# The first layer of a two-layer kernel: who asks for the first inputs, and the order of its first two steps

## The chip, the cores and the metric

The kernel runs on one NeuronCore of a Trainium2 chip. The metric is the device time of one execution in microseconds (us). Engines are named as in the profile: PE is TensorE (matrix products), PEld its weight loads, DVE is VectorE, ACT is ScalarE, POOL is GpSimd, SP is SyncE, which does nothing but issue transfers. A name with a q (ACTq, SPq) is an engine's queue side: the issuing of a transfer or a control instruction.

## The reference, cut to what matters

The inputs are eight items of 128 tokens x 512 channels. The program has two layers; the change touches only the first.

```python
# layer 0
c     = einsum('bij,bkj->bik', x, weight[adapter_ids])        # "condition": 512x512 weights picked per item
y     = c @ W_base.T + b_base                                 # "base"
z     = c @ lora_A[active].T                                  # 16 experts x rank 8
alpha = softmax(log(prior + EPS) + c @ router_W.T + router_b) # over the active experts
x1    = x + y + sum_e alpha_e * SCALING * (z_e @ lora_B_e.T)
# layer 1
q, k, v from x1; RMS norm; rotary angles pos * inv_freq -> cos, sin
attention over a paged cache and the new keys; output product; Hadamard, fp8 rounding, last product
```

## The kernel before, in words

The program has two blocks, one after the other, and every engine arrives at the end of the first before any goes on. The first block (`first_layer`, lines 233 to 861) computes layer 0 and writes x1, transposed, to DRAM, with tables of cosines and sines and the masks. The second (attention and last layer) takes the rest of the time. Its work isn't touched.

In the first block each engine runs a list of steps, step -1 (SP only), 0, 1, ... 9. An item enters at step i and leaves PE at step i+2. In step s PE handles these things, by name in the code:

- the condition product of item s (line 448): 16 fp32 products of 128x128x128, two records each in the trace, so 32 records; it reads `xt` (the input, transposed, 256 KB) and `wc` (the picked weights, 1 MB), which are double buffers: the transfer for item s+2 is issued when the product of item s is done (`next_condition`, lines 357 to 364, semaphore `c_done`);
- the base product of item s-1 (`base_product`, through `split3`, lines 160 to 162): 24 products over 328 columns, in two halves (`z_put`: the adapter and router columns, `y_put`: the rest); operands are split in a high and a low part (`w0_hi`, `w0_lo`, `ct_hi`, `ct_lo`), since the product runs on rounded fp32;
- the adapter work of item s-2: a transpose of `zs` (line 435, the tile `zt_bank`), the product with `lora_b` (line 459), and after the base product four transposes of `x1` (line 464).

What feeds PE:

- ACT makes `w0_hi` of the base weights, four pieces (line 516, records `w_hi<-front`, as `w0` lives in the tile `front`); then in each step `ct_hi` of the condition result (line 571), `w_hi` of a chunk of the next layer's weights `raw` (line 574), `Exp` for the router (`router_exp`, line 523) and `zst` (line 530). In step 1 it also computes `Sin` twice (lines 565 and 567). A change of function needs a table load (`ACT_TABLE_LOAD`).
- DVE first computes small things, then the angles (lines 720 to 736, in the tile `attn`), then `w0_lo` for three of the four pieces (line 758; POOL makes the first, line 631). In each step: `base_sum` of item s-2 (line 767), `first_sum` (line 778, the x1 of item s-2), `ct_lo` (`condition_lo`, line 785), then a chain from the router's logits to `zs` of item s-1 (lines 797 to 811), and the low part of the transposed x1 (line 836). In step 0 it also clamps the angles and makes the factors of the rotary tables (`angles_in_range`, lines 741 to 748), in step 1 the masks (line 846).
- POOL, in each step: `w_lo` of the raw chunk (line 638), the rotary table of item s-1 (line 651, four operations), the bias addition on `xn` of item s-1 (line 659, semaphore `xb_out`, which `base_sum` waits for), and `x1b` of item s-2 (line 678).
- SP issues all inputs in the order of its own list. In step -1: `xt` 0, `wc` 0, two halves of `w0`, `xt` 1, `wc` 1, then `lora_b`, `page_i`, `seq_i`; then two `raw` chunks, `xn` 0, the biases; and when the first condition product is done, `xt` 2 and `wc` 2. ACT issues the small rows, the integers and the ids at its start (lines 506 to 508), ahead of any computation.

Each engine works strictly in the order of its list. Step 1 is an exception to the usual order of PE, ACT and DVE: there PE does the base product of item 0 first and the condition product of item 1 after it; DVE makes `ct_lo` of item 1 after `zs` of item 0 (`base_first`); ACT does `router_exp` and the two `Sin` before `ct_hi` of item 1.

Of the kernel before, what the change touches and what calls it, by code (L numbers as in the profile page):

```python
# [18 lines left out]
ALU = mybir.AluOpType  # L19
# [131 lines left out]
def flat(ap):  # L151

    return ap.rearrange("o p n -> (o p) n")
# [79 lines left out]
def first_layer(nc, sem_ctx, s_spare, t, shared, scratch):  # L233
# [6 lines left out]
    with ctx:  # L240
# [99 lines left out]
        def _(sp):  # L340
            def body(st):
                p, q = st.parity(), st.parity(-1)
                if st.fixed and st.value == -1:

                    _, adapters = nc.values_load_multi_w_load_instructions(
                        t["ids"][0:1, B * NPP:B * NPP + 2], engines=[sp.engine], min_val=0, max_val=ADAPTERS - 1)
                    for u in two:
                        sp.dma_start(xt[u][:, :], flat(t["xt"][u:u + 1])).then_inc(s_xt[u], 16)
                        sp.dma_start(wc[u][:, :], flat(t["adapter_w"][bass.ds(adapters[u], 1)])).then_inc(s_wc[u], 16)
                        if u == 0:  # L350
                            for j in two:
                                sp.dma_start(w0[:, 2 * j:2 * j + 2, :], t["w0"][:, 2 * j:2 * j + 2, :]).then_inc(s_w0[j], 16)
                    sp.dma_start(lora_b[:, :], t["lora_b"]).then_inc(s_lora, 16)
                    sp.dma_start(page_i[:, :], t["page_of_row"]).then_inc(s_pages, 16)
                    sp.dma_start(seq_i[:, :], t["seq"]).then_inc(s_seq, 16)
# [50 lines left out]
        def _(pe):  # L406
# [6 lines left out]
            def body(st):  # L413
# [22 lines left out]

                if st.fixed and st.value == 1:
                    base_product()
                if st.has(-2, B) and not (st.fixed and st.value == 2):
# [43 lines left out]
                elif st.has(-2, B):  # L483
                    adapter_product()
                if st.has(-1, B) and not last_base and not (st.fixed and st.value == 1):
                    base_product()
# [18 lines left out]
        def _(act):  # L505
            act.dma_start(small[:, :], t["small_rows"].partition_broadcast(128)).then_inc(s_rows, 16)
            act.dma_start(ints[:, :], t["ints"].partition_broadcast(128)).then_inc(s_rows, 16)
            act.dma_start(shared.ids[:, :], t["ids"]).then_inc(s_ids, 16)
            for s in shared.by_engine["act"]:
                act.sem_inc(s, 1)  # L510
# [7 lines left out]
            def body(st):  # L518
# [40 lines left out]
                if st.fixed and st.value == B + 1:  # L559
                    table_stores()  # L560
                    stores()
                if st.fixed and st.value == 1:
                    router_exp()
                    act.wait_ge(s_sin, 1)
                    nc.scalar.activation(sin[:, :, :], angle[:, :, :], ACT.Sin).then_inc(s_sin, 1)
                    act.wait_ge(s_sin, 3)
                    nc.scalar.activation(cos[:, :, :], turns[:, :, :], ACT.Sin).then_inc(s_sin, 1)
# [7 lines left out]
                if not (st.fixed and st.value == B + 1):  # L575
                    table_stores()
                if st.has(-1, B) and not (st.fixed and st.value in (1, B)):
                    router_exp()
# [33 lines left out]
        def _(pool):  # L612
# [20 lines left out]
            def body(st):  # L633
                p = st.parity()
                if st.has(0, AHEAD):
# [3 lines left out]
                                            ALU.subtract).then_inc(ev["w_lo_a"], 1)  # L639
                if st.has(-1, B):  # L640

                    if st.fixed and st.value == 1:
                        pool.wait_ge(s_sin, 4)
                        pool.wait_ge(s_factor, 1)
                    if not st.fixed or st.value >= 3:
                        pool.wait_ge(s_tab[st.parity(-3)], st.loads(-3))
                    b = st.number(lambda v: v - 1)
                    table = rope[st.parity(-1)][:, :].rearrange("p (k j m n) -> p k j m n", k=2, j=2, m=2)
                    for j, wave in enumerate((cos, sin)):
                        for k in two:  # L650
                            last = nc.gpsimd.tensor_tensor(table[:, k, j], factor[:, k, j],
                                                           wave[:, bass.ds(b, 1), :].to_broadcast([128, 2, half]), ALU.mult)
                    last.then_inc(ev["rope_out"], 1)
                if st.has(-1, B):
                    if st.fixed and st.value == 1:
                        pool.wait_ge(s_wide, 16)
                    q = st.parity(-1)
                    pool.wait_ge(s_xn[q], st.loads(-1))
                    nc.gpsimd.tensor_tensor(xn[q][:, :], xn[q][:, :], bias0, ALU.add).then_inc(ev["xb_out"], 1)
                if st.fixed and st.value == B:  # L660
# [31 lines left out]
        def _(dve):  # L692
# [25 lines left out]
            def angles():  # L718
# [10 lines left out]
                for part in TWO_PI_PARTS[1:]:  # L729
                    chain(nc.vector.scalar_tensor_tensor(out=cos[:, :, :], in0=turns[:, :, :], scalar=-part,  # L730
                                                         in1=cos[:, :, :], op0=ALU.mult, op1=ALU.add))

                chain(nc.vector.tensor_scalar(turns[:, :, :], angle[:, :, :], 0.5 / PI, ROUND_INT, ALU.mult, ALU.add))
                chain(nc.vector.tensor_scalar(turns[:, :, :], turns[:, :, :], -ROUND_INT, None, ALU.add))
# [4 lines left out]
            def angles_in_range():  # L739

                nc.vector.tensor_scalar(angle[:, :, :], angle[:, :, :], PI_IN, -PI_IN, ALU.min, ALU.max).then_inc(s_sin, 1)
                chain(nc.vector.tensor_scalar(turns[:, :, :], cos[:, :, :], PI / 2, PI_IN, ALU.add, ALU.min))
                nc.vector.tensor_scalar(turns[:, :, :], turns[:, :, :], -PI_IN, None, ALU.max).then_inc(s_sin, 1)

                for k, scale in ((0, SCALE), (1, 1.0)):
                    w1, w2 = (norm_w[:, k * D + lo:k * D + lo + half] for lo in (0, half))
                    for j, (w, sign) in enumerate(((w1, 1.0), (w2, 1.0), (w2, -1.0), (w1, 1.0))):
                        last = nc.vector.tensor_scalar(factor[:, k, j // 2, j % 2, :], w, sign * scale, None, ALU.mult)
                last.then_inc(s_factor, 1)
# [5 lines left out]
            for c in range(1, CH):  # L755
                dve.wait_ge(s_w0_hi, c + 1)
                at = slice(c * L0COLS, (c + 1) * L0COLS)
                nc.vector.tensor_tensor(w0_lo[:, at], w0[:, c, :], w0_hi[:, at].bitcast(F32), ALU.subtract).then_inc(s_w0_lo, 1)

            def body(st):  # L760
# [26 lines left out]

                base_first = st.fixed and st.value == 1
                if st.has(0, B) and not base_first:
                    condition_lo()  # L790
                if st.fixed and st.value == 0:
                    angles_in_range()
                if st.has(-1, B):
# [21 lines left out]
                                                   op0=ALU.mult, op1=ALU.mult).then_inc(ev["zs_out"], 1)  # L815
                if base_first:
                    condition_lo()
                if last_base:
# [19 lines left out]
                if st.fixed and st.value == B + 1:  # L838

                    dve.wait_ge(ev["kn_hi"], step_done(0))  # L840
                    nc.vector.tensor_tensor(shared.kt_lo[:, L:KEYS], shared.ring[0][:, 0:S], shared.kt_hi[:, L:KEYS].bitcast(F32),
                                            ALU.subtract).then_inc(ev["kn_lo"], 1)
                if st.fixed and st.value == 1:
                    dve.wait_ge(s_seq, 16)
# [872 lines left out]
```

## Time and profile before

| | |
|---|---|
| median of 3 runs | 1229.84 us (1228.51, 1229.84, 1230.2) |
| the profiled execution | 1232.45 us |
| its span in the profile | 1230.6 us |
| granted TensorE clock, mean | 0.993 of full speed |
| PE / DVE / ACT / POOL busy | 97% / 80% / 60% / 77% of the span |
| first block | from 0 to about 96 us |
| DMA | 155.24 MB, mean 126 GB/s; 285 GB/s in the first 96 us |

The profile is one execution. Its times are in us from the start of the span. "Idle before, releaser" is the time for which an engine did nothing ahead of an instruction, and what ended it. Matmul records overlap, as each is longer than the distance to the next.

### The profile page before, as it was taken

Reading aid. Unit: us, or ns where it says so; the run is one execution under the profiler, and the core shown is the slowest. Engines: PE = TensorE matmul, PEld = TensorE weight load, DVE = VectorE, ACT = ScalarE, POOL = GpSimd, SP = SyncE. Lnnn points to the kernel's source line nnn. Section 1 sums busy time; section 2 is a strip of 40 time slices with the busy share of each in tenths; the row PEclk is TensorE's granted clock in tenths of the full one; section 3 lists DMA queues with packets and bytes.
Section 4 is the critical chain, followed back from the end, with each engine's and each line's share of the span. In section 5 each row is a group of like instructions: output and inputs, shape, how many; then the busy total and the mean of one; then the engine's idle time right before and its main releaser. Section 6 shows DMA issues by size and latency. Waiting matters only on the chain.

```text
span 1230.6 us, 30310 instructions
## 1 busy us (share of the span) xinstructions
PE 1193.2 (97%) x7096; PEld 1043.9 (85%) x7096; DVE 978.7 (80%) x2200; ACT 743.2 (60%) x1994; POOL 951.1 (77%) x1115
## 2 busy tenths in 40 slices
PE   5998999999999999999999999999999999999887
PEld 5986888888888888888888888888888888888765
DVE  6547888888888888888788888888888888888557
ACT  4226666666666666666666666666666666666422
POOL 2877888888888888888888888888788888788425
PEclk9999999999999999999999999999999999999889
DMA  7966444434444444444434444444444444442002
GB/s 298 328 227 216 126 120 117 116 103 125 123 121 116 117 106 121 123 121 124 109 104 122 123 121 122 113 105 119 125 120 123 117 104 115 124 120 63 26 18 103
DMA packets 203658, 155.24 MB, mean 126 GB/s; under 512 B 157161, under 2 KB 157290, under 8 KB 202610
## 3 DMA queue, kind: packets, MB, share of 16 engines
q1 hardware_dynamic: 191968, 130.35, 37.7%
q0 software_dynamic: 8192, 16.79, 4.7%
q10 hardware_dynamic: 3474, 7.81, 1.6%
q8 instruction: 10, 0.16, 0.1%
q14 instruction: 14, 0.11, 0.0%
HBM read 144.35 MB, written 10.51 MB: 126 GB/s over the span
## 4 chain that ended last, share of the span: by engine, by line
PE 86%; DVE 2%; POOL 1%; issue 1%; ACT 1%; DMA 1%; SPq 0%; POOLq 0%; DVEq 0%; ACTq 0%
PE slot L1073 17%; PE ring_pair L1042 11%; PE slot L160 7%; PE slot L162 7%; PE slot L161 7%; PE o_bank L160 6%; PE o_bank L161 6%; PE o_bank L162 6%; PE wo_bank L160 5%; PE wo_bank L162 5%; PE wo_bank L161 5%; PE ring_pair L1116 2%; PE slot L1149 1%; DMA x1ts<-x1t_scratch 1%; PE ring_pair L1003 1%
## 5 line engine op out<-in xcount | busy, mean ns | idle before, releaser
L186 POOL DMA_INDIRECT vraw<-in_v_rows,rows x256 | 252.6, 987 | 115.9 <-issue 61.7
L1198 ACT CAST pt_hi<-ring_pair 128x512 fp32r<-128x512 f32 x320 | 187.4, 587 | 190.2 <-PE ring_pair L1042 189.2
L1377 POOL TENSOR_SCALAR prob<-prob,rsum 128x640 f32<-128x640 f32 x256 | 228.9, 912 | 55.2 <-DVE rsum L1491 55.1
L1264 ACT ACTIVATE prob<-score,nbias,rms 128x640 f32<-128x640 f32 x256 | 236.3, 923 | 42.1 <-DVE nbias L1485 41.7
L1413 DVE TENSOR_TENSOR pt_lo<-ring_pair,pt_hi 128x512 fp32r<-128x512 f32 x320 | 218.8, 684 | 45.1 <-ACT pt_hi L1198 44.9
L1481 DVE CUSTOM_DVE_ANT_0 score<-slot,mask 128x640 f32<-128x640 f32 x256 | 208.1, 813 | 1.6 <-ACT prob L1264 1.1
L1042 PE MATMUL ring_pair<-ident,prob 128*128 128x128 f32 x1280 | 191.3, 272 | 0.6 <-POOL prob L1377 0.6
L1042 PEld LDWEIGHTS ring_pair<-ident,prob 128*128 128x128 f32 x1280 | 156.8, 141 | 35.8 <-POOL prob L1377 1.0
L160 PE MATMUL slot<-w_hi,x1ts 128*128 (+1 forms) x512 | 178.8, 349 | 1.9 <-DMA x1ts<-x1t_scratch 1.9
L162 PE MATMUL slot<-w_hi,x1ts 128*128 (+1 forms) x512 | 173.3, 339 | 0.0
L161 PE MATMUL slot<-w_lo,x1ts 128*128 (+1 forms) x512 | 173.3, 338 | 0.0
L1073 PE MATMUL slot<-kt_hi,ct_hi 128*128 128x320 f32 x512 | 137.5, 349 | 2.8 <-ACT front L1245 1.4
L160 PE MATMUL o_bank<-pt_hi,v_hi 128*128 128x512 f32 x320 | 133.3, 417 | 3.9 <-DVE pt_lo L1413 3.8
L161 PE MATMUL o_bank<-pt_lo,v_hi 128*128 128x512 f32 x320 | 127.3, 398 | 0.0
L162 PE MATMUL o_bank<-pt_hi,v_lo 128*128 128x512 f32 x320 | 126.9, 397 | 0.0
L1073 PE MATMUL slot<-kt_hi,ct_lo 128*128 128x320 f32 x512 | 116.5, 309 | 0.0
L1450 DVE TENSOR_TENSOR w_lo<-raw,w_hi 128x640 f32 (+1 forms) x64 | 116.1, 1815 | 0.0
L1073 PE MATMUL slot<-kt_lo,ct_hi 128*128 128x320 f32 x512 | 115.5, 306 | 0.0
L160 PEld LDWEIGHTS slot<-w_hi,x1ts 128*128 128x128 f32 x512 | 96.5, 189 | 21.9 <-DMA x1ts<-x1t_scratch 2.1
L1328 POOL TENSOR_TENSOR front<-front 128x640 f32<-128x640 f32 x63 | 100.1, 1588 | 18.9 <-DVE front L215 18.8
L160 PE MATMUL wo_bank<-w_hi,o_hi 128*128 (+1 forms) x256 | 108.0, 422 | 3.2 <-DVE o_lo L1418 3.2
L162 PEld LDWEIGHTS slot<-w_hi,x1ts 128*128 128x128 f32 x512 | 96.7, 189 | 11.7
(201 smaller groups left out, 2632.6 us busy)
## 6 DMA issues: line engine op xcount, KB each, us to landing
x1ts<-x1t_scratch SPq DMA_DIRECT2D x62, 512.0 KB, 3.7
raw<-in_weights SPq DMA_DIRECT2D x71, 320.0 KB, 2.9
mask<-mask_scratch SPq DMA_DIRECT2D x64, 320.0 KB, 3.3
kraw<-in_k_pages SPq DMA_DIRECT2D x1024, 16.0 KB
rope<-rope_scratch SPq DMA_DIRECT2D x64, 256.0 KB, 2.9
wc<-in_adapter_w SPq DMA_DIRECT2D x8, 1024.0 KB, 7.8
vraw<-in_v_rows,rows POOLq DMA_INDIRECT x256
x1t_scratch<-x1t ACTq DMA_DIRECT2D x5, 512.0 KB, 4.5
```

Of the source, the lines that this page charges most:

```text
L160: nc.tensor.matmul(out, a_hi, b_hi, start=first and j == 0, stop=False)
L161: nc.tensor.matmul(out, a_hi, b_lo, start=False, stop=False)
L162: done = nc.tensor.matmul(out, a_lo, b_hi, start=False, stop=last and j == n - 1)
L186: nc.gpsimd.indirect_dma_start(vraw[:, c, :], None, t["v_rows"], bass.IndirectOffsetOnAxis(rows[:, c:c + 1], 0)).then_inc(s_v, 16)
L1042: last = nc.tensor.transpose(bank[:, h * S:(h + 1) * S], prob[i1][:, h, kt * 128:(kt + 1) * 128], ident[:, :])
L1073: last = nc.tensor.matmul(halves[:, b, 0:HALF], a, k[:, b * HALF:(b + 1) * HALF], start=first, stop=final)
L1198: nc.scalar.copy(pt_hi[u][:, :], ring[kt % 2][:, :]).then_inc(ev[f"pt_hi_out{kt}"], 1)
L1264: nc.scalar.activation(prob[i0][:, h, :], score[h % 2][:, :], ACT.Exp, bias=nbias[:, h:h + 1], scale=rms[i0][:, h:h + 1], accum_out=psum_r ...
L1377: last = nc.gpsimd.tensor_scalar(prob[i0][:, h, :], prob[i0][:, h, :], rsum[:, h:h + 1], 1.0, ALU.mult, ALU.mult)
L1413: nc.vector.tensor_tensor(pt_lo[u][:, :], ring[kt % 2][:, :], pt_hi[u][:, :].bitcast(F32), ALU.subtract).then_inc(ev[f"pt_lo_out{kt}"], 1)
L1450: nc.vector.tensor_tensor(w_lo[:, bass.ds(at, WC)], raw[i1][:, :], w_hi[:, bass.ds(at, WC)].bitcast(F32), ALU.subtract).then_inc(ev["w_lo_ ...
L1481: nc.vector.tensor_tensor_reduce(out=by_half(score[h % 2][:, :]), in0=by_bank(slot[st.parity(1 + h)][:, :])[:, :, 0:HALF], in1=by_half(mas ...
```

## The change

It has four parts, all within steps -1 to 1 of the first block but for POOL's.

1. `xt` 0 and the first half of `w0` are issued by ACT, behind its three small transfers, and no longer by SP. SP then issues `wc` 0, the second half of `w0`, `xt` 1, `wc` 1.
2. The exception of step 1 goes: PE does the condition product of item 1 and then the base product of item 0; DVE makes `ct_lo` of item 1 before it works on the logits of item 0; ACT does `ct_hi` and `w_hi`, then the two `Sin` (now `waves`), then `router_exp`.
3. DVE's angle work is cut in three: the cosine's part stays ahead of `w0_lo`; the sine's part (`sine_rest`) comes behind `w0_lo` and ahead of step 0; the factors (`factors`) come late in step 1.
4. POOL does the bias addition ahead of the rotary table, in every step.

```diff
@@ SP, step -1
-                    for u in two:
-                        sp.dma_start(xt[u][:, :], flat(t["xt"][u:u + 1])).then_inc(s_xt[u], 16)
-                        sp.dma_start(wc[u][:, :], flat(t["adapter_w"][bass.ds(adapters[u], 1)])).then_inc(s_wc[u], 16)
-                        if u == 0:
-                            for j in two:
-                                sp.dma_start(w0[:, 2 * j:2 * j + 2, :], t["w0"][:, 2 * j:2 * j + 2, :]).then_inc(s_w0[j], 16)
+                    sp.dma_start(wc[0][:, :], flat(t["adapter_w"][bass.ds(adapters[0], 1)])).then_inc(s_wc[0], 16)
+                    sp.dma_start(w0[:, 2:4, :], t["w0"][:, 2:4, :]).then_inc(s_w0[1], 16)
+                    sp.dma_start(xt[1][:, :], flat(t["xt"][1:2])).then_inc(s_xt[1], 16)
+                    sp.dma_start(wc[1][:, :], flat(t["adapter_w"][bass.ds(adapters[1], 1)])).then_inc(s_wc[1], 16)
@@ PE
-                if st.fixed and st.value == 1:
-                    base_product()
...
-                if st.has(-1, B) and not last_base and not (st.fixed and st.value == 1):
+                if st.has(-1, B) and not last_base:
                     base_product()
@@ ACT
             act.dma_start(shared.ids[:, :], t["ids"]).then_inc(s_ids, 16)
+            act.dma_start(xt[0][:, :], flat(t["xt"][0:1])).then_inc(s_xt[0], 16)
+            act.dma_start(w0[:, 0:2, :], t["w0"][:, 0:2, :]).then_inc(s_w0[0], 16)
...
-                if st.fixed and st.value == 1:
-                    router_exp()
+                def waves():
                     act.wait_ge(s_sin, 1)
...
+                if st.fixed and st.value == 1:
+                    waves()
-                if st.has(-1, B) and not (st.fixed and st.value in (1, B)):
+                if st.has(-1, B) and not (st.fixed and st.value == B):
                     router_exp()
@@ POOL: these lines move ahead of the rotary table
+                if st.has(-1, B):
+                    if st.fixed and st.value == 1:
+                        pool.wait_ge(s_wide, 16)
+                    q = st.parity(-1)
+                    pool.wait_ge(s_xn[q], st.loads(-1))
+                    nc.gpsimd.tensor_tensor(xn[q][:, :], xn[q][:, :], bias0, ALU.add).then_inc(ev["xb_out"], 1)
@@ DVE
+            def sine_rest():
+
                 chain(nc.vector.tensor_scalar(turns[:, :, :], angle[:, :, :], 0.5 / PI, ROUND_INT, ALU.mult, ALU.add))
                 chain(nc.vector.tensor_scalar(turns[:, :, :], turns[:, :, :], -ROUND_INT, None, ALU.add))
                 for part in TWO_PI_PARTS:
...
+            def factors():
...
+            sine_rest()
...
-                base_first = st.fixed and st.value == 1
-                if st.has(0, B) and not base_first:
+                if st.has(0, B):
                     condition_lo()
...
-                if base_first:
-                    condition_lo()
...
+                if st.fixed and st.value == 1:
+                    factors()
                 if st.fixed and st.value == 1:
                     dve.wait_ge(s_seq, 16)
```

## Rows read from the trace of the kernel before

**Rows 1.** Chain that ended last, 0 to 110 us: start, us, what; its first piece.

```profile
96.07 0.07 issue
```

**Rows 2.** What PE waited for, 0 to 100 us: in total, times, longest.

```profile
PE slot L448 <- DMA wc<-in_adapter_w: 9.6, 1, 9.6
PE slot L160 <- DVE w_lo L758: 2.9, 1, 2.9
...
PE zt_bank L435 <- DVE zs L811: 0.8, 1, 0.8
PE xt_bank L459 <- issue: 0.4, 1, 0.4
```

**Rows 3.** PE in order of time: start, us, line, out<-in, count, idle before and releaser.

```profile
9.57 5.29 PE L448 MATMUL slot<-xt,wc 128*128 128x128 f32 x32 [9.57 <-DMA wc<-in_adapter_w]
17.76 0.39 PE L160 MATMUL slot<-w_hi,ct_hi 128*128 128x328 f32 x1 [2.90 <-DVE w_lo L758]
...
21.44 7.31 PE L448 MATMUL slot<-xt,wc 128*128 128x128 f32 x64
...
104.62 0.64 PE L160 MATMUL slot<-w_hi,x1ts 128*128 128x512 f32 x1 [1.85 <-DMA x1ts<-x1t_scratch]
```

**Rows 4.** Stretches: us, busy us of PE, PEld, DVE, ACT, POOL, granted clock, DMA share, GB/s.

```profile
3.00:4.00 1.00, 0.00 (x0) 0.00 (x0) 0.02 (x1) 0.20 (x1) 0.29 (x3) 1.00 0.14 33
12.00:13.00 1.00, 1.00 (x8) 1.00 (x7) 1.00 (x1) 0.78 (x2) 1.00 (x1) 1.00 1.04 436
23.00:24.00 1.00, 1.00 (x11) 1.00 (x10) 0.00 (x0) 0.97 (x2) 0.00 (x0) 1.00 0.17 56
39.00:48.00 9.00, 9.00 (x66) 8.31 (x65) 4.45 (x14) 2.45 (x6) 7.17 (x10) 1.00 0.87 308
106.00:108.00 2.00, 2.00 (x6) 1.56 (x5) 0.83 (x1) 0.16 (x1) 2.00 (x3) 0.50 0.87 268
```

**Rows 5.** Issue to landing, us: wc of items 0, 1, 2, issued at 3.73, 5.99, 15.47.

```profile
wc<-in_adapter_w SPq DMA_DIRECT2D x1, 1024.0 KB, 5.6
wc<-in_adapter_w SPq DMA_DIRECT2D x1, 1024.0 KB, 9.8
wc<-in_adapter_w SPq DMA_DIRECT2D x1, 1024.0 KB, 8.8
```

**Rows 6.** DVE in order of time, 10 to 21 us.

```profile
10.20 0.43 DVE L733 TENSOR_SCALAR attn<-attn 128x512 f32<-128x512 f32 x1
...
11.12 3.56 DVE L736 SCALAR_TENSOR_TENSOR attn<-attn 128x512 f32<-128x512 f32 x3
14.72 2.34 DVE L758 TENSOR_TENSOR w_lo<-front,w_hi 128x656 fp32r<-128x656 f32 x3
16.98 0.68 DVE L785 TENSOR_TENSOR ct_lo<-slot,ct_hi 128x512 fp32r<-128x512 f32 x1
...
18.37 1.72 DVE L743 TENSOR_SCALAR attn<-attn 128x512 f32<-128x512 f32 x1
```

**Rows 7.** Line 736 alone: duration in ns, least, median, most.

```profile
L736 DVE SCALAR_TENSOR_TENSOR attn<-attn x3: 692/692/2111, 11.1 to 14.0; 128x512 f32<-128x512 f32 x3
```

**Rows 8.** DVE in order of time, 31 to 36 us.

```profile
31.23 0.76 DVE L767 TENSOR_TENSOR xn<-slot,xn 128x328 f32<-128x328 f32 x2 [2.91 <-POOL xn L659]
...
34.80 0.35 DVE L811 SCALAR_TENSOR_TENSOR zs<-ring_pair,column,alpha 128x128 f32<-128x128 f32 x1
```

**Rows 9.** ACT in order of time: the second half of w0, and the table for Sin.

```profile
12.59 1.38 ACT L516 CAST w_hi<-front 128x656 fp32r<-128x656 f32 x2 [0.22 <-DMA front<-in_w]
...
21.71 1.28 ACT L565 ACT_TABLE_LOAD   x1
23.00 0.63 ACT L565 ACTIVATE attn<-attn 128x512 f32<-128x512 f32 x1
```

**Rows 10.** POOL in order of time: w_lo of w0's first piece, and the first rotary table.

```profile
11.82 1.59 POOL L631 TENSOR_TENSOR w_lo<-front,w_hi 128x656 fp32r<-128x656 f32 x1 [8.52 <-ACT w_hi L516]
...
28.00 1.88 POOL L651 TENSOR_TENSOR rope_a<-attn 128x128 f32<-128x128 f32 x4
```

More of the change, by code:

```diff
@@ L653, in body @@
                     last.then_inc(ev["rope_out"], 1)
[L654 to L659, printed above, removed]
                 if st.fixed and st.value == B:
```

## The prediction

> **What bounds the kernel now.** I read the chain of waits first. Within 0 to 110 us its earliest piece is at 96.07 us [rows 1]: the chain ends at the barrier between the two blocks. Nothing in the second block is edited, so the change is worth what it moves the end of the first block, if the rest follows unchanged. In the first block I then read PE's waits [rows 2] beside its order in time [rows 3]. From 39 to 48 us PE is busy 9.00 of 9.00 us [rows 4], and no wait of that size stands in its later steps: the loop is bound by PE, so a microsecond won ahead of it reaches the barrier. What PE can win is therefore its own idle time at the front: 2.90 us ahead of the first base product, 0.81 us for `zs` of item 1, 0.41 us ahead of the first adapter product [rows 2], and the 9.57 us before it starts.
>
> **The order of work (part 2).** Before: the first condition product runs 9.57 to 14.86, PE idles to 17.76, the base product of item 0 takes 17.76 to 21.44 (3.68), and the two condition products of items 1 and 2 take 7.31 together, 3.65 each [rows 3]. So condition 1 ends at 21.44 + 3.65 = 25.09 and condition 2 starts there.
> After: condition 1 goes into the idle gap. It needs `wc` 1, landed at 5.99 + 9.8 = 15.8 [rows 5]; with the earlier transfers below this becomes 14.9, so it runs from about 15 to 18.7. The base product follows, 18.7 to 22.4. Condition 2 could start at 22.4, which would win 2.7 us. But `wc` 2 lands at 15.47 + 8.8 = 24.3 [rows 5]. Before, that was 0.8 us early and so hidden; now it ends the wait. It can't be pulled in by an earlier issue: it stands behind a full backlog (436 GB/s at a DMA share of 1.04 in 12 to 13 us; 56 GB/s at 0.17 only in 23 to 24 us [rows 4]), and all those bytes still come first.
>
> **The transfers (part 1).** The same bytes are moved. What is won is idle DMA time: in 3 to 4 us the share is 0.14 with 33 GB/s [rows 4]. SP first issues at 3.12 us and ACT has finished its own three issues at about 2.2, so data can start about 0.9 us earlier. I take 0.9 us for the whole backlog (bounds 0, if the early data only displaces itself, and 1.2, the gap plus the two issues that SP no longer makes). Then `wc` 2 lands at 23.4, condition 2 starts at 23.5 (PE's wait costs about 0.1), and the gain there is 25.09 - 23.5 = 1.6 us.
> `wc` 0 itself now has `w0`'s first half beside or ahead of it: 656 KB at 436 GB/s are 1.5 us, less the 0.9 us of the early start and less 0.6 us of SP's earlier issue of `wc` 0, so it lands between 1.5 us earlier (nothing ahead of it) and 0.6 later than the 9.3 us of before. Either way condition 0 ends by 15.6, the base product by 23.0, still ahead of `wc` 2: this costs nothing as long as `wc` 2 is last.
> The Trainium skill (DMA: Bandwidth & Descriptors, Queues, rings and completion order) says that each DMA engine goes round the queues that have work, packet by packet, so the half of `w0` on ACT's queue would share with `wc` 0 and not wait behind it. This speaks against the edit, and by it `wc` 0 would land late by the 0.6 us above. The sum stays as it is; no row of before has both queues loaded at once.
>
> **DVE (part 3).** Is `ct_lo` of item 0 ready by 18.7? Before, three angle operations took 3.56 us, two of 692 ns and one of 2111 ns [rows 6, 7], the long one while POOL ran line 631 from 11.82 to 13.41 [rows 10]. After: `w0`'s second half lands near 11.7 (ACT's pieces began at 12.59 [rows 9], less 0.9), ACT's last piece ends at 13.1, DVE's last `w0_lo` (2.34 / 3 = 0.78 each [rows 6]) at 14.0. Then the sine's part: two scalar operations of 0.43 and three of 0.69, about 3.0 us, to 17.0; `ct_lo` 0.68, to 17.7. That is 1.0 us ahead of 18.7. If POOL's `w_lo` of the raw chunk falls on one operation it adds 2.11 - 0.69 = 1.4 us: the base product then starts at 19.1 and ends at 22.8, still hidden by `wc` 2. Cost 0; cover 1.0 us, and 1.0 us more behind the base product.
> The Trainium skill (SBUF — State Buffer, on the port pair shared by VectorE and GpSimd) calls this an exclusive lock held for a whole instruction. The 2111 ns agree. It would charge up to two such locks, 2.8 us, to the sine's part in its new place, and that result is the last rival.
>
> **ACT.** `Sin` and `Exp` change places. ACT makes `ct_hi` 1 at 18.7 to 19.3, `w_hi` to 20.0, then table 1.28, two `Sin` of 0.63 [rows 9], table 1.28, and `Exp`: 20.0 + 3.8 + 0.3 = 24.1, if the clamped angles are there by 21.3 (DVE has them at about 20.1: 17.7 plus three operations, one of them blocked as the 1.72 us in [rows 6]). `zs` of item 0 is then ready at 25.1, before 22.7. PE asks for it after condition 2, at 23.5 + 3.65 = 27.15. Cost 0, cover 2 us. The third table load, that stood behind the first step, is gone; it wasn't on the path.
>
> **POOL (part 4).** Before, `base_sum` of item 0 waited 2.91 us for `xn` [rows 8], because POOL first made a rotary table, 1.88 us [rows 10]. That made DVE's chain of step 2 late: `zs` of item 1 ended at 35.15 [rows 8] and PE idled 0.81 us [rows 2]. After: `w_hi` of chunk 1 comes at 20.0 and not behind the condition product at 25, so POOL adds the bias by 23. DVE is free for `base_sum` at about 27.5 (25.1, factors 0.9, masks up to 1.7), through `first_sum` and `ct_lo` at 30.1. The base product of item 1 starts at 28.3 (29.8 less 1.6, rounded up), its first half is there at 30.2, the logit chain takes 1.9 (33.28 to 35.15): `zs` at 32.1. PE asks for it after the base product and the four transposes, at about 32.4. So the 0.81 us go, by a margin of 0.3 us: I count 0.8 (bounds 0 and 0.81). The 0.41 us stay: transpose, ACT, product is a chain that nothing shortens. In the later steps PE has no idle time to win.
>
> **The sum.** 1.6 + 0.8 = 2.4 us off the profiled execution's 1232.45 (span 1230.6 and 1.85 around it): 1230.05. The median of the runs is 2.61 us below that execution, so I take 1229.84 - 2.4 = **1227.4 us**. A difference under 0.2%, 2.46 us, is about what can't be told from no change: the forecast lies on that edge.
>
> **The rivals.**
> A. The backlog doesn't shift (0 for 0.9): `wc` 2 still lands at 24.3, and 0.7 us are won there and 0 to 0.8 after: 1228.3 to 1229.1. For: shares of 0.85 and more from 4 us on; against: the nearly empty 3 to 4 us. Chance 0.25.
> B. `wc` 2 isn't last: its landing lags the bytes (share 0.17 at 23 us while it is still out), and with ACT's queue the lag shrinks. Then PE runs through, 2.9 + 0.8 = 3.7 won, up to 4.1 with a slightly earlier start: 1225.7 to 1226.1. Chance 0.15.
> C. Slower: the sine's part now stands between `w0_lo` and `ct_lo` 0, uncovered. If `w0`'s second half, behind `wc` 0, comes 2 us late and two operations are blocked (2.8), `ct_lo` is ready at 22.5 and not 17.7. It begins to cost anything beyond the forecast from about 19.7 and makes the kernel slower than before from 21.4 on. At 22.5 the base product ends at 26.2, 1.1 us later than before; PE has idled 3.8 us by then. Behind the barrier, after PE had been without work for 1.85 us up to 104.62 [rows 3], its granted clock stood at 0.50, 1.2 GHz, in 106 to 108 us [rows 4], so the base product could take up to 3.68 more. Time: 1230.9, or 1234 with the clock. Against: 2.90 us of idle time at 14.86 were followed by products at full rate. Chance 0.10.
> The forecast itself has 0.50, with its own range 1226.3 to 1228.6.
> What else can move the total by a microsecond is the half-rate stretch behind the barrier: 2 us at half rate [rows 4] are 1 us lost, and it is somewhat longer than that. It may move or vanish with the shift, in either direction, in every case.
>
> **How the numbers follow.** Range: from B with the half-rate stretch gone, 1225.2, to C without its clock, 1230.6. Faster by over 0.2% means below 1227.4: half of the forecast's case (0.25), all of B (0.15), a little of A with the stretch gone (0.03): 0.43. Slower by over 0.2% is C with the clock, and what I don't see: 0.09. The rest, 0.48, is no difference.
>
> **What would show it.** Condition 1 right behind condition 0 on PE, with no wait for `w_lo`. A wait of PE for DMA `wc` of about 1.1 us ahead of condition 2, near 23.5 us: absent in B, longer and later in A. `ct_lo` of item 0 ready before the base product could start, else C. No wait of PE for `zs` of item 1. The chain's piece at 96.07 moves to about 93.7, and the time from it to the end stays. Wrong would be a barrier that moved by less than 0.7 or more than 4.1 us, or a second block whose length changed by more than the half-rate stretch.

## The result, and the profile after

| | before | changed |
|---|---|---|
| median of 20 runs | 1230.39 us (1227.08 to 1234.63) | 1225.47 us (1224.05 to 1230.68) |
| ratio | | 0.9969, 95% interval 0.9958 to 0.9980 |
| profiled execution: span | 1230.6 us | 1223.1 us |

The change makes the kernel 0.31% faster, 4.9 us between the medians (2.5 to 5.2 by the interval). The forecast was 2.4 us less than 1229.84. The time lies in the whole stated range (1225.2 to 1230.6 us), 0.3 us above its lower end, but below the 1226.3 to 1228.6 given for the forecast's own case: the gain is twice the forecast. The profiles and the experiments say why in large part.

The chain of waits of the changed kernel, 0 to 110 us (start, us, what), answers to [rows 1]:

```profile
94.27 0.07 issue
...
95.84 6.99 DMA x1ts<-x1t_scratch
```

The barrier moved from 96.07 to 94.27, by 1.8 us. PE's waits of the changed kernel, 0 to 100 us, answer to [rows 2]; PE in order of time to [rows 3]:

```profile
PE slot L444 <- DMA wc<-in_adapter_w: 11.2, 1, 11.2
...
PE xt_bank L455 <- issue: 0.4, 1, 0.4
```

```profile
11.15 9.61 PE L444 MATMUL slot<-xt,wc 128*128 128x128 f32 x64 [11.15 <-DMA wc<-in_adapter_w]
20.52 0.40 PE L160 MATMUL slot<-w_hi,ct_hi 128*128 128x328 f32 x1
...
24.23 3.73 PE L444 MATMUL slot<-xt,wc 128*128 128x128 f32 x32
...
33.45 0.27 PE L433 MATMUL zt_bank<-ident,zs 128*128 128x128 f32 x1
```

The waits for `w_lo` (2.9 us) and for `zs` (0.81 us) are gone. But PE starts 1.6 us later than before, and the first two condition products take 9.6 us; items 1 and 2 together took 7.31 [rows 3]. The issue of `wc` 1 and what VectorE did (answering to [rows 5, 6, 8]):

```profile
wc<-in_adapter_w SPq DMA_DIRECT2D x1, 1024.0 KB, 10.7
```

```profile
15.69 2.14 DVE L737 SCALAR_TENSOR_TENSOR attn<-attn 128x512 f32<-128x512 f32 x3
17.91 0.69 DVE L789 TENSOR_TENSOR ct_lo<-slot,ct_hi 128x512 fp32r<-128x512 f32 x1
...
28.50 0.73 DVE L771 TENSOR_TENSOR xn<-slot,xn 128x328 f32<-128x328 f32 x2
...
32.95 0.35 DVE L814 SCALAR_TENSOR_TENSOR zs<-ring_pair,column,alpha 128x128 f32<-128x128 f32 x1
```

The stretches that answer to [rows 4]: the idle DMA time at 3 us is partly filled (0.14 before, 0.78 now), the loop is PE-bound as before, and the half-rate stretch behind the barrier now lies earlier, mostly where PE's work was not last.

```profile
3.00:4.00 1.00, 0.00 (x0) 0.00 (x0) 0.00 (x0) 0.00 (x0) 0.29 (x3) 1.00 0.78 146
...
39.00:48.00 9.00, 9.00 (x67) 8.40 (x66) 4.43 (x14) 2.36 (x5) 8.09 (x12) 1.00 0.94 349
98.00:101.00 3.00, 3.00 (x13) 3.00 (x12) 1.72 (x5) 1.83 (x4) 2.75 (x6) 0.50 0.84 235
```

Of the 7.5 us between these two spans, 1.8 arise in front of the barrier and 1.5 in the first step behind it. The distance then stays at 3.2 to 3.4 us through 62 steps of the attention (by the starts of line 202 on VectorE), and the last 4.2 come behind 1130 us, where the kernel before had four half-rate stretches in that execution (at 1146, 1163, 1180 and 1194 us) and the changed one had one (at 1187). So the spans alone don't say what the edit is worth. Two questions were left: which part carries the gain, and where the rest over 1.8 us comes from.

### The profile page after: what moved, and what is told of

Same layout as the page of the kernel before. It is cut to its first block, busy times and chain, and to the rows that moved or that the text cites. A ratio compares the mean times of both kernels' runs of the same rounds, so it can differ in the third digit from the quotient of the medians.

```text
span 1223.1 us, 30310 instructions
## 1 busy us (share of the span) xinstructions
PE 1188.8 (97%) x7096; PEld 1041.8 (85%) x7096; DVE 976.8 (80%) x2200; ACT 741.6 (61%) x1993; POOL 949.5 (78%) x1115
## 4 chain that ended last, share of the span: by engine, by line
PE 86%; DVE 3%; POOL 1%; issue 1%; ACT 1%; DMA 1%; SPq 0%; POOLq 0%; DVEq 0%; ACTq 0%
PE slot L1076 17%; PE ring_pair L1045 11%; PE slot L160 7%; PE slot L162 7%; PE slot L161 7%; PE o_bank L160 6%; PE o_bank L161 6%; PE o_bank L162 6%; PE wo_bank L160 5%; PE wo_bank L162 5%; PE wo_bank L161 5%; PE ring_pair L1119 2%; DMA x1ts<-x1t_scratch 1%; PE slot L1152 1%; PE ring_pair L1006 1%
```

## The experiments

In the table, "barrier" is the first piece of the chain in each kernel's one profile, and "mean span" the mean over its timed runs with its standard error, in us. The kernel before had a mean span of 1228.56, 1228.38 and 1228.25 (standard error of each 0.25 or less) in the three groups of runs beside these. A barrier is one reading: in the three profiles of the kernel before it lies between 96.07 and 97.72, so a difference of half a microsecond between two kernels' barriers shows nothing by itself.

| kernel | barrier | mean span | ratio of times, 95% |
|---|---|---|---|
| changed | 94.27 | 1224.45 ± 0.45 | 0.9969 (0.9958 to 0.9980) |
| order only | 93.81 | 1224.81 ± 0.45 | 0.9967 (0.9956 to 0.9978) |
| transfers only | 97.55 | 1229.00 ± 0.38 | 1.0004 (0.9995 to 1.0014) |
| bias first only | 97.41 | 1228.27 ± 0.45 | 0.9999 (0.9988 to 1.0011) |
| changed, pause | 96.42 | 1227.62 ± 0.53 | 0.9993 (0.9980 to 1.0007) |
| changed, long pause | 98.83 | 1229.02 ± 0.31 | 1.0006 (0.9994 to 1.0018) |
| changed, PE kept busy | 94.37 | 1225.67 ± 0.65 | 0.9978 (0.9964 to 0.9991) |
| changed, xt alone on ACT | 94.12 | 1224.52 ± 0.56 | 0.9967 (0.9952 to 0.9982) |
| changed, sine first | 93.76 | 1224.97 ± 0.50 | 0.9973 (0.9960 to 0.9986) |
| before, gap filled | 96.11 | 1227.23 ± 0.51 | 0.9989 (0.9978 to 0.9999) |
| order only, wc 2 early | 92.71 | 1223.50 ± 0.57 | 0.9963 (0.9950 to 0.9975) |

### The new orders without the new transfers

```diff
-                    sp.dma_start(wc[0][:, :], flat(t["adapter_w"][bass.ds(adapters[0], 1)])).then_inc(s_wc[0], 16)
...
+                    for u in two:
+                        sp.dma_start(xt[u][:, :], flat(t["xt"][u:u + 1])).then_inc(s_xt[u], 16)
...
-            act.dma_start(xt[0][:, :], flat(t["xt"][0:1])).then_inc(s_xt[0], 16)
-            act.dma_start(w0[:, 0:2, :], t["w0"][:, 0:2, :]).then_inc(s_w0[0], 16)
```

> The changed kernel with its transfers as before: SP asks for xt 0, wc 0 and both halves of w0, ACT for neither; the orders of PE, ACT, DVE and POOL are the new ones. Theory (the transfers delay the first condition product, wc 0 lands at 10.9 us and not at 9.3, and the order alone is worth more): PE starts near 9.6, condition 0 and 1 end near 18.5 to 19, the base product follows, and condition 2 waits for wc 2 or not until about 24; the barrier between the blocks at 93.5 to 94.5, time 1224.5 to 1228. Rival (the transfers carry the gain, since DVE's w0_lo is late without them): the base product starts at 19.5 or later and the barrier stays at 95 or later, time 1228 or more.

Measured: 1227.54 us against 1230.70, barrier 93.81. PE started at 9.01, the base product at 18.83, and condition 2 at 23.67. PE in order of time, and the landing of `wc` 2 issued at 16.05:

```profile
23.67 3.81 PE L446 MATMUL slot<-xt,wc 128*128 128x128 f32 x32 [0.99 <-issue]
```

```profile
wc<-in_adapter_w SPq DMA_DIRECT2D x1, 1024.0 KB, 7.5
```

`wc` 2 landed at 23.6 and PE had waited 1.0 us for it: the wait that the forecast named is there in this kernel. The new orders (parts 2 to 4) carry the whole gain: with them and without the new transfers the time is as with both, and the two can't be told apart (mean spans 1224.81 ± 0.45 and 1224.45 ± 0.45). The barrier is 0.5 us earlier here, in one profile of each.

### The new transfers alone

```diff
-                    for u in two:
-                        sp.dma_start(xt[u][:, :], flat(t["xt"][u:u + 1])).then_inc(s_xt[u], 16)
...
+                    sp.dma_start(wc[0][:, :], flat(t["adapter_w"][bass.ds(adapters[0], 1)])).then_inc(s_wc[0], 16)
...
+            act.dma_start(xt[0][:, :], flat(t["xt"][0:1])).then_inc(s_xt[0], 16)
+            act.dma_start(w0[:, 0:2, :], t["w0"][:, 0:2, :]).then_inc(s_w0[0], 16)
```

> The kernel before with part 1 alone: ACT asks for xt 0 and the first half of w0. Theory: PE starts at 11.1 in place of 9.6, but its base product waited for DVE until 17.76 anyway; DVE's angle chain ends as before, so w_lo and ct_lo come at 17.7 to 18.5 and the barrier stays within 1 us of 96.1: no difference, 1229 to 1232. Rival (the earlier bytes are the gain): barrier at 95 or earlier, time 1228 or less.

Measured: 1231.52 us against 1230.70, no difference. PE and VectorE in order of time:

```profile
11.54 6.22 PE L446 MATMUL slot<-xt,wc 128*128 128x128 f32 x32 [11.54 <-DMA wc<-in_adapter_w]
19.21 0.39 PE L160 MATMUL slot<-w_hi,ct_hi 128*128 128x328 f32 x1 [1.45 <-issue]
```

```profile
8.55 1.69 DVE L726 TENSOR_SCALAR attn<-attn 128x512 f32<-128x512 f32 x1
```

The base product starts at 19.21, 1.4 us later than before, and the barrier is at 97.55, later than the 1 us that I had allowed. `wc` 0 landed at 11.3, so `ct_hi` was late; and one angle operation took 1.69 us in place of 0.43, while POOL made the first `w0_lo`, which now comes early. PE's gap ahead of the base product was 1.45 us, and no half-rate stretch followed it.

### The bias addition first, alone

```diff
                 if st.has(-1, B):
+                    if st.fixed and st.value == 1:
+                        pool.wait_ge(s_wide, 16)
+                    q = st.parity(-1)
+                    pool.wait_ge(s_xn[q], st.loads(-1))
+                    nc.gpsimd.tensor_tensor(xn[q][:, :], xn[q][:, :], bias0, ALU.add).then_inc(ev["xb_out"], 1)
+                if st.has(-1, B):
...
```

The same lines go from their old place behind the rotary table.

> The kernel before with part 4 alone: POOL adds the bias ahead of the rotary table. Theory: base_sum of item 0 no longer waits 2.9 us for POOL, zs of item 1 comes in time, and PE's wait of 0.81 us goes; nothing else moves: barrier at 95.3, time 0.8 us less than before. Rival (PE's wait has another end, as POOL's w_lo of chunk 1 is late as before): PE still waits for zs, barrier at 96, no difference.

Measured: 1230.47 us against 1230.70, no difference. PE in order of time, two of its idle gaps:

```profile
17.80 0.44 PE L160 MATMUL slot<-w_hi,ct_hi 128*128 128x328 f32 x1 [2.38 <-DVE w_lo L758]
...
36.46 0.33 PE L435 MATMUL zt_bank<-ident,zs 128*128 128x128 f32 x1 [0.49 <-DVE zs L811]
```

VectorE's wait for POOL fell from 2.91 us [rows 8] to 1.23, PE's wait for `zs` from 0.81 to 0.49: POOL's `w_lo` of chunk 1 still comes late, as the rival had it. By itself part 4 doesn't win the 0.81 us; whether it is needed beside the order of step 1 isn't shown, as no run has the new order without part 4. The base product of item 0 took 5.2 us in this kernel: a half-rate stretch from 18.0 to 21.4 us lies in it, and the barrier came at 97.41. That was the clue for the last experiments.

### A pause at the end of the first block

```diff
+        idle = sb("idle", [128, DM])
...
             run_steps(dve, 0, 4, B, END, body)
+            nc.vector.memset(idle[:, :], 0.0).then_inc(s_chain, 1)
+            dve.wait_ge(s_chain, count[0] + 1)
+            for j in range(2):
+                nc.vector.tensor_tensor(idle[:, :], idle[:, :], idle[:, :], ALU.add).then_inc(s_chain, 1)
+                dve.wait_ge(s_chain, count[0] + 2 + j)
```

The long pause has `range(5)` in place of `range(2)`.

> The changed kernel with three operations on a tile of its own added at the end of VectorE's list in the first block, some 1.8 us that move the barrier back to where it was before, 96 us. The changed kernel gained 4.9 us in the median but its barrier moved by 1.8. Theory (the other 3 us are half-rate stretches of PE's clock, which fall otherwise when the second block starts at another time from the kernel's start): the second block takes as long as in the kernel before again, 1230 us in all. Rival (the 3 us come from the edits themselves, or by chance from the runs drawn): time 1227, the changed kernel's plus 1.8.

> The changed kernel with six operations of VectorE added at the end of the first block, 4.3 us in all (the shorter pause had three, moved the barrier by 2.15 us and cost 3.2 us in the mean). Theory (the second block's length depends on when it starts, by the half-rate stretches): cost is not 4.3 but anything from 2 to 6, and the mean clock of the runs differs from both, with a count of half-rate stretches other than 4.1. Rival (the second block has a fixed length): cost 4.3 over the changed kernel, 1229.9.

Measured: the short pause moved the barrier by 96.42 - 94.27 = 2.15 us and the mean span by 3.2 ± 0.7; the long one by 4.56 and 4.6 ± 0.5. The mean number of half-rate stretches, worked out from each run's mean clock (a stretch lasts 3.4 us in the traces), was 2.5 in the changed kernel, 4.1 and 4.3 with the pauses, 3.9 in the kernel before. The long pause gives the rival's number, a second block of fixed length; the short one costs 1.0 ± 0.7 more than its own length, too little to tell. So the theory that the other 3 us come from where the barrier lies gets no support: within these errors a microsecond ahead of the barrier is worth a microsecond. The median of the short pause (1230.17) is the theory's 1230, but a median says little here, as the changed kernel's runs fall in two clusters, near 1225 and near 1229.5.

The pauses aren't a clean test, though. They make PE wait 3.4 and 5.6 us at the barrier in place of 1.2, and behind that wait the granted clock stays at 0.50 for 6.8 us (97 to 105 and 98 to 106 us) and not for 3.4 as in the changed kernel: so one half-rate stretch more seems to come from the pause itself. One of these microseconds, in the changed kernel and with the short pause:

```profile
103.00:104.00 1.00, 1.00 (x5) 0.82 (x6) 0.70 (x2) 1.00 (x4) 0.84 (x2) 1.00 1.02 405
```

```profile
103.00:104.00 1.00, 1.00 (x6) 1.00 (x4) 0.92 (x3) 0.62 (x2) 0.92 (x2) 0.50 1.05 411
```

The kernel with the long pause has the changed kernel's work up to the barrier, and there PE waited for `wc` 2, issued at 16.36 and landed at 24.3:

```profile
24.32 3.81 PE L445 MATMUL slot<-xt,wc 128*128 128x128 f32 x32 [1.40 <-issue]
```

So whether PE or `wc` 2 is last ahead of condition 2 differs from one execution to the next.

### PE kept busy until wc 0 lands

```diff
             pe.wait_ge(s_consts, 2)
+            for _ in range(22):
+                nc.tensor.matmul(zt_bank[:, 0:S], ident[:, :], ident[:, :], start=True, stop=True)
```

> The changed kernel with 22 products of ident with itself at the head of PE's list, from 3.3 us until wc 0 lands at 10.9 (their results are used nowhere). Theory (condition 0 at half rate is on the path: 6.0 us where 3.65 are possible): condition 0 ends at 14.7, condition 1 at 19.3 (it then waits for wc 1, landed at 15.6), the base product at 23.0, and wc 2, issued 2 us earlier, lands near 23: barrier 1 us earlier than in the changed kernel, 93.3. Rival (another wait takes its place, DVE's ct_lo at 18.6): base product no earlier than 20, barrier at 94 or later.

Measured: 1227.07 us against 1230.05, barrier 94.37, as in the changed kernel. PE in order of time, and the landing of `wc` 2, issued at 16.19:

```profile
4.76 7.25 PE L411 MATMUL zt_bank<-ident 128*128 128x128 f32 x44 [4.76 <-issue]
11.84 7.31 PE L446 MATMUL slot<-xt,wc 128*128 128x128 f32 x64
...
23.74 3.81 PE L446 MATMUL slot<-xt,wc 128*128 128x128 f32 x32 [0.96 <-issue]
```

The two condition products now take 7.31 us instead of 9.61, and the base product starts at 18.91 instead of 20.52. But `wc` 2 lands at 23.7 and takes the place as last: PE waits 0.96 us for it. Neither the theory's barrier (93.3) nor the rival's start of the base product (20) came true. In the changed kernel the PE chain (24.2) and `wc` 2 (23.2) end within 1 us of each other, so speeding up PE alone can win no more than that; here condition 2 starts 0.5 us earlier.

This half microsecond is then lost at the barrier. PE's last transposes start at 90.84, 0.43 us earlier than in the changed kernel (91.27), but SP was still issuing transfers:

```profile
92.92 0.99 SPq L399 DMA_DIRECT2D mask<-mask_scratch x1
```

In the changed kernel that issue starts at 91.08. In eleven of the twelve profiles without a pause the barrier lies 3.0 us behind the start of PE's last transposes; in this one it lies 3.5 us behind, so here SP and not PE arrived last.

### xt 0 alone asked for by ScalarE

```diff
-                    sp.dma_start(w0[:, 2:4, :], t["w0"][:, 2:4, :]).then_inc(s_w0[1], 16)
+                    for j in two:
+                        sp.dma_start(w0[:, 2 * j:2 * j + 2, :], t["w0"][:, 2 * j:2 * j + 2, :]).then_inc(s_w0[j], 16)
...
-            act.dma_start(w0[:, 0:2, :], t["w0"][:, 0:2, :]).then_inc(s_w0[0], 16)
```

> The changed kernel, but the first half of w0 is asked for by SP again, behind wc 0; ACT asks for xt 0 alone. Theory (w0's half on ACT's queue shares with wc 0 and delays it, from 9.3 to 10.9): wc 0 lands at 9 or earlier, PE starts there, barrier at 93.3 to 93.9. Rival (xt 0 on ACT's queue is what delays it, or the small rows): wc 0 at 10 or later, barrier at 94.2.

Measured: 1225.98 us against 1230.05, barrier 94.12. `wc` 0, issued at 3.58, landed at 10.0; in profiles with all of the early transfers on SP it lands at 8.5 to 9.3, with the half of `w0` on ACT's queue at 10.3 to 11.3. SP's own start, which varies between 3.1 and 3.6 us, is mixed into this; counted from its issue `wc` 0 took 6.4 us here, against 4.8 to 5.6 with all on SP and 6.8 to 8.0 with both on ACT's queue. So the half of `w0` seems to explain part of the delay and `xt` 0 another part, as far as one profile of this kernel can show; the theory's 9 was missed.

### The sine's part back in its old place

```diff
             angles()
+            sine_rest()
             for c in range(1, CH):
...
-            sine_rest()
```

> The changed kernel, but VectorE does the sine's part ahead of w0_lo, as before. Theory (part 3 only pays while VectorE would otherwise wait for w0_hi, which it no longer does with its late start): w0_lo and ct_lo end at the same 18.6, base product at 20.5, barrier at 94.3 as in the changed kernel. Rival (w0_lo is on the path): ct_lo and w0_lo later by up to 2 us, barrier at 95 to 96.

Measured: 1226.57 us against 1230.05, barrier 93.76. VectorE in order of time:

```profile
17.65 0.68 DVE L789 TENSOR_TENSOR ct_lo<-slot,ct_hi 128x512 fp32r<-128x512 f32 x1
```

`ct_lo` starts at 17.65, where it started at 17.91 in the changed kernel; the base product can't start before 20.0. Part 3 wins nothing that these runs can show (mean spans 1224.97 ± 0.50 and 1224.45 ± 0.45): with condition 1 ahead of the base product, VectorE has 1.5 to 2 us to spare either way.

### The kernel before, profiled twice more

No edit.

> The kernel before, unchanged, profiled once more. In nine profiles the mean span of a kernel's runs, less the barrier's place in its profile, is 1130.2 to 1131.5 us; only for the kernel before it is 1132.4 (1228.5 less 96.07). Theory (its barrier usually comes later than in the one profile, since PE's idle gap of 2.4 to 2.9 us ahead of the first base product is often followed by a half-rate stretch in it, as the profile of the bias-first kernel shows at 18.0 us): with such a stretch the barrier is at 97 to 98, without one at 96. Rival (96.07 is typical, and the other 1 to 3 us of the gain lie in the second block): barrier at 95.7 to 96.5, no stretch before 90 us.

> The same kernel once more, for the same question: theory, barrier at 97 to 98 where a half-rate stretch falls in the first base product or where the first condition product runs at half rate for longer; rival, 96.0 again.

Measured: barriers at 97.72 and 97.48. The first base product of the first of these in PE's order of time, and the stretches at 18 and 19 us (columns as in [rows 4]):

```profile
17.85 0.39 PE L160 MATMUL slot<-w_hi,ct_hi 128*128 128x328 f32 x1 [3.88 <-DVE w_lo L758]
...
23.07 7.31 PE L448 MATMUL slot<-xt,wc 128*128 128x128 f32 x64
```

```profile
18.00:19.00 1.00, 1.00 (x6) 1.00 (x7) 1.00 (x1) 0.65 (x1) 0.99 (x1) 0.77 0.98 348
19.00:20.00 1.00, 1.00 (x5) 1.00 (x5) 0.97 (x4) 0.00 (x0) 0.00 (x0) 0.50 1.13 451
```

The base product takes 23.07 - 17.85 = 5.2 us and not 3.68 [rows 3]: PE's clock stood at its lower level of 1.2 GHz. The same in the second profile, behind a gap of 2.15 us:

```profile
17.62 0.39 PE L160 MATMUL slot<-w_hi,ct_hi 128*128 128x328 f32 x1 [2.15 <-DVE w_lo L758]
```

Of four profiles with this order of steps and SP's transfers (the three of the kernel before and bias first only), three show it. The one that the forecast was made from does not. But it isn't the shortest: its span is 1230.6 us, those of the two others 1229.5 and 1229.2, and each of the three has five half-rate stretches in all. An early barrier and a short execution are two things.

### The gap of the kernel before, filled

```diff
                 if st.fixed and st.value == 1:
+                    for _ in range(9):
+                        nc.tensor.matmul(zt_bank[:, 0:S], ident[:, :], ident[:, :], start=True, stop=True)
                     base_product()
```

> The kernel before with nine products of ident with itself on PE between the first condition product and the first base product, 2.1 us of the idle gap; results are used nowhere. Theory (the gap itself costs, by the half-rate stretch it lets in): no stretch in the first block, barrier at 96.0 to 96.5, mean span 0.5 to 1.5 us below that of the kernel before. Rival (the gap costs only its own length): no difference or up to 0.3 us more.

Measured: 1228.70 us against 1229.82, ratio 0.9989 (0.9978 to 0.9999), mean span 1.0 us below that of the kernel before, barrier 96.11. PE in order of time, and 18 to 22 us with the clock at 1.00 throughout:

```profile
15.21 2.17 PE L439 MATMUL zt_bank<-ident 128*128 128x128 f32 x18
17.66 0.39 PE L160 MATMUL slot<-w_hi,ct_hi 128*128 128x328 f32 x1 [0.27 <-issue]
```

```profile
18.00:22.00 4.00, 4.00 (x30) 4.00 (x29) 3.52 (x15) 1.35 (x3) 1.33 (x1) 1.00 1.01 405
```

Work that nobody uses makes the kernel 1.0 ± 0.6 us faster, the interval only just clear of 1. That it does so by keeping the stretch out of the base product is likely but not shown: one of the four unfilled profiles has no stretch there either. The runs' mean clocks point the same way, with 2.6 half-rate stretches on average against 3.9 in the kernel before.

### wc 2 asked for ahead of xn 0 and the biases

```diff
+                if st.fixed and st.value == 0:
+                    sp.wait_ge(s_ids, 16)
+                    next_condition()
                 if st.has(0, B):
                     sp.wait_ge(ev["x1_out"], st.past(-2))
...
-                if st.fixed and st.value == 0:
-                    sp.wait_ge(s_ids, 16)
-                    next_condition()
```

> The order-only kernel (transfers of the kernel before, the new orders), with SP asking for xt 2 and wc 2 ahead of xn 0 and the biases, as soon as the first condition product is done. Theory (in the order-only kernel PE waited 1.0 us for wc 2, landed at 23.6, at the end of the backlog): wc 2 lands near 21.3, 0.75 MB earlier in the queue, condition 2 starts at 22.6 right behind the base product, barrier at 92.8, 1 us ahead of order-only's 93.8; mean span 1223.8. Rival (the backlog is refilled, or the biases now come too late for base_sum): PE waits as before or for zs, barrier at 93.8 or later.

Measured: 1225.65 us against 1229.82, barrier 92.71, the earliest of all, 1.1 us ahead of order only. PE and the landing of `wc` 2, issued at 14.97:

```profile
22.65 3.73 PE L446 MATMUL slot<-xt,wc 128*128 128x128 f32 x32
```

```profile
wc<-in_adapter_w SPq DMA_DIRECT2D x1, 1024.0 KB, 6.7
```

It lands at 21.7 and is no longer last. What PE now waits for is `wc` 1, 1.04 us ahead of condition 1:

```profile
15.39 3.81 PE L446 MATMUL slot<-xt,wc 128*128 128x128 f32 x32 [1.04 <-issue]
```

The kernel has the lowest mean span, 4.75 us below the kernel before, but its difference from the changed kernel isn't measured: they ran in different groups, and the intervals overlap (0.9950 to 0.9975 and 0.9958 to 0.9980).

## Why the prediction was right, and where it was not

The direction was as forecast, and the wait that the new order takes away; the size was half of what was measured, and one of the two parts counted in it, the transfers, wins nothing that the runs can show. By its steps:

- **The order of work.** Right in kind: condition 1 fills the gap, no wait for `w_lo` is left, and order only shows that the new orders carry the gain. The wait for `wc` 2 was the step that failed in the changed kernel's profile. `wc` 2 landed at 23.2 (forecast 23.4), but PE came to it only at 24.2, so PE's own chain was last, and the gain there against the forecast's profile was 25.09 - 24.23 = 0.9 us and not 1.6. The wait that the forecast named does occur: 1.40 us in the kernel with the long pause, 0.99 in order only, 0.96 with PE kept busy.
- **The transfers.** The forecast took 0.9 us of its 1.6 from a backlog that shifts. Between the two profiles `wc` 2 did land 1.1 us earlier, but that is luck: without ACT's transfers it landed at 23.3 to 23.6 in five other profiles (order only, bias first only, the two repeats and the filled kernel), with them and the new orders at 23.0 to 24.3 in five. No run shows the 0.9 us; order only keeps the whole gain without it. The landing of `wc` 0 was mis-sized: 10.9, 1.6 us later than before, where the bound was 0.6 (and the forecast's own terms, 1.5 - 0.9 - 0.6, give 0). The Trainium skill (DMA: Bandwidth & Descriptors, Queues, rings and completion order) says that each DMA engine goes round the queues that have work, packet by packet. The trace agrees in kind: the half of `w0` on ACT's queue landed at 6.9, long ahead of `wc` 0, and `wc` 0 came late. The statement that this costs nothing as long as `wc` 2 is last was right as a condition, and the condition didn't hold in this profile. The first condition product also took 6.0 us instead of 5.3, but it took 5.2 to 6.6 in profiles with all transfers on SP, so this isn't put down to the change.
- **VectorE.** `ct_lo` ended at 18.6, forecast 17.7, with the base product at 20.5: covered. The three sine operations took 2.14 us; none was blocked. An earlier operation was, 1.68 us for one of 0.43, while POOL made the first `w0_lo` (7.70 to 9.31 us); it cost nothing. The Trainium skill (SBUF — State Buffer, SBUF: two separate sides) has the shared port pair as an exclusive lock held for the whole instruction, and this trace agrees: the operation starts at 7.91 and ends at 9.59, 0.3 us behind POOL's.
- **ScalarE.** `zs` of item 0 ended at 27.20 and not at 25.1, still ahead of PE's transpose at 27.80, with 0.6 us of cover left, not 2.
- **POOL and zs of item 1.** The 0.81 us went, and `zs` ended at 33.30 with the transpose at 33.45: the margin of 0.3 was 0.15 us. But part 4 alone doesn't win it (0.49 of the 0.81 us stay in bias first only).
- **The baseline.** The step that made the sum too small by half: 1229.84 less 2.4 took the profiled execution of the kernel before as typical ahead of the barrier. Usually its barrier is at 97.5 and not at 96.07, as a half-rate stretch lies in the first base product. The forecast had written, against rival C, that 2.90 us of idle time were followed by products at full rate; in three other profiles gaps of 2.15, 2.38 and 3.88 us were not. The edit removes the gap, and with it this loss: barrier 97.5 to 94.3, 3.2 us. How much of the stretch's cost reaches the end is known only from the filled kernel, 1.0 ± 0.6 us.
- **The second block.** The mean spans differ by 1228.4 - 1224.45 = 4.0 ± 0.5 us. The barrier explains 2.9 to 3.2 of it, by whether the stretch comes in three of four executions or in all. About 1 us is left, with a standard error of 0.5, and isn't settled: chance, or fewer half-rate stretches in the second block. That their number follows from when the barrier falls was my theory. The filled kernel and the short pause speak against it: their barriers lie at 96.11 and 96.42, and they have 2.6 and 4.1 stretches. The forecast had named a second block whose length changes by more than one half-rate stretch as a sign of being wrong. Between the two profiles it changed by far more, from 1134.5 to 1128.8 us (span less barrier), so by its own sign the sum was made on two executions that don't compare; only the means of the runs bring the distance down to about 1 us.

The rivals fared no better as wholes. A's landing at 24.3 didn't come in the changed kernel's profile, but its premise, a backlog that doesn't shift, is what the other profiles rather show. B's mechanism came in part: PE ran through without waiting for `wc` 2; its barrier of 92 to 92.4 didn't, as PE had started 1.6 us late. C didn't come. That the measured time is nearest to B's 1225.7 to 1226.1 is luck: the gain over the forecast comes from an untypical profile of the kernel before, and not from a barrier as early as B's.

## What to carry to other kernels

Price an idle gap of TensorE at more than its length: look in several profiles at whether the granted clock falls right behind it, for one profile may show the lucky case. Where two chains end within 1 us of each other (here the products and the transfer of the next weights), shortening one is worth at most the distance to the other, and an engine that only issues transfers can take up the rest at the barrier. Moving a transfer to a second queue brought its bytes forward here at the expense of the one that the first product waits for. And compare a term of a forecast with several profiles of either kernel: one pair agreed on 0.9 us that the others don't show.

## What the runs showed of the hardware that I had not expected

- The granted clock fell to 0.50 behind gaps of 2.15, 2.38 and 3.88 us but not behind one of 2.90, in programs with the same work ahead of the gap. Where it fell, the base product took 5.2 us in place of 3.68.
- With a pause on VectorE that made PE wait 3.4 or 5.6 us at the barrier, the granted clock stayed at 0.50 behind it for 6.8 us, and not for 3.4.
- Each transfer on ScalarE's queue that was issued by 2.6 us, `xt` 0 alone among them, came with a later `wc` 0 on SP's queue: landed at 10.0 to 11.3 against 8.5 to 9.3.
- The times of the changed kernel fall in two clusters 4.5 us apart (13 runs up to 1226.4, six from 1228.9 on), and the runs with more time show a lower mean clock (0.994 for most, against 0.997).
